# A graph convolution on one core: row one-hots of a count made on ScalarE as steps, a mending transfer over 128 partitions, and two orders moved

## The chip, the cores and the metric

The kernel runs on one core of a Trainium2 chip. The metric is device time in microseconds from the first to the last instruction of the slowest core, here the only one. The change is judged by medians of several runs.

## The reference

Two edge-conditioned graph convolutions with a maximum over incoming edges, then a residual and a layer norm. There are 50,000 nodes with 96 features, 50,000 edges sorted by their target `dst`, and 32 features on each edge.

```python
def conv(x, src, dst, edge_attr, W_msg, W_edge, W_root, b):
    msg = x[src] @ W_msg + edge_attr @ W_edge
    agg = segment_max(msg, dst, num_segments=50000)
    agg = where(isneginf(agg), 0, agg)          # nodes without edges
    return agg + x @ W_root + b
c1 = leaky_relu(conv(x,  src, dst, edge_attr, W1_msg, W1_edge, W1_root, b1))
c2 = leaky_relu(conv(c1, src, dst, edge_attr, W2_msg, W2_edge, W2_root, b2))
out = layernorm(x + c2)                          # per node, eps 1e-5, no scale or shift
```

## The kernel before, in words

Edges and nodes are cut into 98 groups of 512 (`GROUPS`, `GROUP`; 128 partitions times `U` = 4; the last has 336). Every engine runs a loop over the groups written out in full, and the only order between engines is that of semaphores; on one engine the order of the code holds. There are three stages with a barrier between them.

**Stage one**, one group of edges a step. POOL (GpSimd) gathers `x[src]` with four indirect transfers (L399) into one of 8 slots (`SLOTS`); it may be 8 groups ahead of TensorE's transposes (L430). ScalarE copies the transposed rows (`feat`, L644), TensorE multiplies them by the message weights (L439), DVE (VectorE) runs a maximum over equal targets forward (L227) and backward (L232), TensorE transposes back (L448), ScalarE copies that out (L651) and stores it as `near`. ScalarE also copies edge features into the gathered tile (L636) and stores `feat` for stage two.

Beside this, stage one counts how many edges each node has. The count is a 128 x 392 histogram in PSUM: for each of 400 steps (`HT`) the product of a one-hot of the row code and a one-hot of the column code (L456). They come in 50 batches of 8 steps (`BATCH_AT`, in groups 6 to 59). DVE makes both: `rows_hot`, one comparison of 125 x 1024 elements a batch (L543), and `cols_hot`, eight of 125 x 392 (L546). TensorE takes the batch one group later. Between groups 61 and 62 `finish_counts` turns the counts into prefix sums and tables. From group 62 on, one **lookup** a group finds in these tables the last edge of each `src` node (ScalarE `src_hot` L196, TensorE L208, DVE L216): 36 in stage one (`LOOKUP_A`), the other 62 in stage two (`LOOKUP_B`).

**Stage two**, again per group of edges, gathers from `near` with the looked-up indices (four indirect transfers, L766), forms layer one's output for the source nodes, and makes the second layer's messages and maxima; rows go to the array `both`. A segment that crosses a group border has its maximum in two parts. So DVE works out, for the 97 borders (`CUTS`), which row of `both` has the whole value (`patch_from`) and where it belongs (`patch_to`).

**Stage three**, per group of nodes. POOL first waits until all of `both` is stored, gathers 97 rows (`patch`, L1033), scatters them back (L1037), and after that gathers the nodes' rows, two indirect transfers a group (L1021). Meanwhile SP loads `x` (L996; `XS` = 28 buffers, up to 8 loads under way) and TensorE and ScalarE transpose and copy it (L1052, L1199) for the first 18 groups (`AHEAD`). For each group ScalarE zeroes rows of nodes without edges (`clear_empty`, L1190, four instructions, two groups ahead), scales (`bias`, L1206; `scale`, L1213) and normalizes a quarter (L1230); DVE does the leaky relus (L1105, L1112), statistics and the rest of the norm; TensorE the products. In ScalarE's order of a group, `clear_empty` of group g+2 stands ahead of `bias` of group g.

## Time and profile before

| | us |
|---|---|
| median of 3 runs (1411.29 to 1415.25) | 1413.28 |
| time of the profiled execution | 1410.87 |
| its span, first to last instruction | 1409.1 |
| busy: PE, DVE, ACT, POOL | 1114.8, 1149.0, 740.2, 1011.0 |
| stage one | 0 to about 518 |
| stage two | about 518 to 1021 |
| stage three | about 1019 to 1409 |

Busy time is the time in which an engine had an instruction of the profile in work; issuing an indirect transfer counts as busy on POOL, issuing other transfers counts for no engine. Engines' rows that end with `[0.30 <-issue]` waited that long for nothing that the profile shows.

### The profile page before, as it was taken

Reading aid. Unit: us, or ns where it says so; the run is one execution under the profiler, and the core shown is the slowest. Engines: PE = TensorE matmul, PEld = TensorE weight load, DVE = VectorE, ACT = ScalarE, POOL = GpSimd, SP = SyncE. Lnnn points to the kernel's source line nnn. Section 1 sums busy time; section 2 is a strip of 40 time slices with the busy share of each in tenths; the row PEclk is TensorE's granted clock in tenths of the full one; section 3 lists DMA queues with packets and bytes.
Section 4 is the critical chain, followed back from the end, with each engine's and each line's share of the span. In section 5 each row is a group of like instructions: output and inputs, shape, how many; then the busy total and the mean of one; then the engine's idle time right before and its main releaser. Section 6 shows DMA issues by size and latency. Waiting matters only on the chain.

```text
span 1409.1 us, 22536 instructions
## 1 busy us (share of the span) xinstructions
PE 1114.8 (79%) x6096; PEld 718.7 (51%) x6096; DVE 1149.0 (82%) x3320; ACT 740.2 (53%) x1669; POOL 1011.0 (72%) x1048
## 2 busy tenths in 40 slices
PE   3777777775887848878877869888669999999995
PEld 1444444443665635555545445555246666666653
DVE  4799899997887757777778878877608999999998
ACT  1222222222655534444444435444259999999985
POOL 7777777777777757777777777777447777777762
PEclk9999899997999888999999989999879999999998
DMA  7556556554777656878787777777577777777662
GB/s 154 169 156 168 146 156 166 157 169 115 220 212 201 178 151 192 241 225 241 222 246 215 226 218 235 229 229 218 169 213 207 224 222 223 222 220 221 175 176 91
DMA packets 228097, 275.50 MB, mean 196 GB/s; under 512 B 95551, under 2 KB 168519, under 8 KB 227972
## 3 DMA queue, kind: packets, MB, share of 16 engines
q1 hardware_dynamic: 146602, 113.44, 27.6%
q0 software_dynamic: 38176, 77.02, 24.3%
q10 hardware_dynamic: 43194, 83.59, 15.8%
q8 instruction: 51, 0.84, 0.2%
q14 instruction: 74, 0.61, 0.2%
HBM read 171.09 MB, written 102.82 MB: 194 GB/s over the span
## 4 chain that ended last, share of the span: by engine, by line
DVE 14%; PE 10%; ACT 10%; DMA 10%; POOL 9%; issue 9%; ACTq 1%; SPq 0%; POOLq 0%; DVEq 0%
POOL item_b L766 9%; DMA item_b<-near,index_b 7%; ACT item_n L1190 3%; PE messages_b L793 3%; PE picked L208 3%; DVE c L1105 2%; DVE result L1149 2%; ACT biased L1206 2%; DVE stats L1119 2%; PE pre_b L783 2%; DVE y L982 2%; DVE c L1112 2%; PE pre_b L779 1%; ACT x_cols L1199 1%; PE rows_tb L801 1%
## 5 line engine op out<-in xcount | busy, mean ns | idle before, releaser
L399 POOL DMA_INDIRECT item<-in_x,src_all x392 | 383.8, 979 | 121.9 <-issue 118.4
L766 POOL DMA_INDIRECT item_b<-near,index_b x392 | 370.4, 945 | 129.0 <-issue 106.4
L1021 POOL DMA_INDIRECT item_n<-both,pair_first x196 | 200.5, 1023 | 61.0 <-issue 35.5
L227 DVE TENSOR_TENSOR_SCAN messages_b<-bars,messages_b 96x512 f32<-96x512 bf16 x98 | 125.8, 1284 | 95.7 <-PE messages_b L793 94.4
L227 DVE TENSOR_TENSOR_SCAN messages<-bars,messages 96x512 f32<-96x512 bf16 x98 | 125.9, 1285 | 72.1 <-issue 47.9
L208 PE MATMUL picked<-high,src_hot 128*128 128x196 bf16 x784 | 166.6, 263 | 10.6 <-DVE unused L216 10.6
L208 PE MATMUL picked<-low,src_hot 128*128 128x196 bf16 x784 | 164.8, 262 | 0.0
L914 ACT ACTIVATE lower_b<-pre_b,bias_low 96x512 f32<-96x512 f32 x98 | 66.9, 682 | 179.0 <-PE pre_b L783 178.3
L456 PE MATMUL hist<-cols_hot,rows_hot 125*128 125x392 bf16 x400 | 107.1, 397 | 55.5 <-DVE cols_hot L546 55.4
L1190 ACT ACTIVATE item_n<-item_n,filled 128x192 f32<-128x192 f32 x392 | 144.8, 441 | 10.3 <-DMA item_n<-both,pair_first 10.3
L216 DVE SCALAR_TENSOR_TENSOR unused<-iota,src_col,picked 128x196 bf16<-128x196 int16 x392 | 143.7, 402 | 0.5 <-PE picked L208 0.5
L196 ACT ACTIVATE src_hot<-src_row,row_of 128x512 bf16<-128x512 bf16 x196 | 130.1, 712 | 16.9 <-ACT feat L644 11.0
L651 ACT ACTIVATE rows_both<-rows_t 128x384 f32<-128x384 f32 x98 | 47.9, 489 | 169.9 <-PE rows_t L448 169.2
L783 PE MATMUL pre_b<-ident,item_b 128*96 128x128 f32 x392 | 66.5, 296 | 83.9 <-DMA item_b<-near,index_b 83.7
L1080 PEld LDWEIGHTS pre<-root,c 97*128 97x128 f32 (+1 forms) x784 | 94.8, 191 | 70.7 <-DVE c L1105 70.2
L783 PEld LDWEIGHTS pre_b<-ident,item_b 128*96 128x96 f32 x392 | 44.2, 133 | 158.3 <-DMA item_b<-near,index_b 136.2
L1080 PE MATMUL pre<-root,c 97*128 97x96 f32 (+1 forms) x784 | 110.4, 284 | 17.4 <-DVE c L1105 17.4
L439 PE MATMUL messages<-feat,w 128*96 128x512 f32 x196 | 114.3, 667 | 10.9 <-ACT feat L644 10.9
L232 DVE TENSOR_TENSOR_SCAN back<-bars,messages 96x512 f32<-96x512 bf16 x98 | 118.1, 1205 | 1.9 <-DVE messages L227 0.5
L232 DVE TENSOR_TENSOR_SCAN back_b<-bars,messages_b 96x512 f32<-96x512 bf16 x98 | 118.1, 1206 | 0.1
L779 PE MATMUL pre_b<-feat_b,root 96*96 96x512 f32 x196 | 102.9, 607 | 17.8 <-DMA feat_b<-src_side 17.8
L793 PE MATMUL messages_b<-feat_b,w 128*96 128x512 f32 x196 | 111.7, 654 | 4.1 <-DVE feat_b L834 4.0
(142 smaller groups left out, 2266.3 us busy)
## 6 DMA issues: line engine op xcount, KB each, us to landing
both<-rows_both ACTq DMA_DIRECT2D x97, 384.0 KB, 3.9
src_side<-feat ACTq DMA_DIRECT2D x97, 256.0 KB, 2.6
feat_b<-src_side SPq DMA_DIRECT2D x97, 256.0 KB, 4.4
near<-rows_both ACTq DMA_DIRECT2D x97, 192.0 KB
rows_both<-near SPq DMA_DIRECT2D x97, 192.0 KB
xs<-in_x SPq DMA_DIRECT2D x97, 192.0 KB, 3.1
out<-result SPq DMA_DIRECT2D x97, 192.0 KB, 3.1
src_row<-src_rows SPq DMA_DIRECT2D x98, 128.0 KB, 4.1
```

Source lines behind the costliest of these rows:

```text
L196: last = nc.scalar.activation(src_hot[m.pair][:, k, :], src_row[m.quad][:, :], ACT.Sign, bias=row_of[:, k:k + 1])
L208: last = nc.tensor.matmul(picked[:, u, 0:COLS2], src_hot[m.pair][:, k, u:GROUP:U], part[:, k:GROUPS:ROWS2, :], start=(k == 0 and part is h ...
L216: last = nc.vector.scalar_tensor_tensor(out=unused[:, u, :], in0=iota[:, 0:COLS2], scalar=src_col[:, bass.ds(m.index * U + u, 1)], in1=pic ...
L227: return nc.vector.tensor_tensor_scan(found, bars[:, bass.ds(g.start, g.width)], found, first, ALU.add, ALU.max)
L232: return nc.vector.tensor_tensor_scan(back[g.pair][:, 0:g.width][:, ::-1], bars[:, bass.ds(g.start + 1, g.width)][:, ::-1], messages[g.pai ...
L399: p.indirect_dma_start(item[g.slot][0:g.parts, u, 0:D], None, x[:, :], bass.IndirectOffsetOnAxis(ap=src_all[0:g.parts, g.index * U + u:g.i ...
L766: nc.gpsimd.indirect_dma_start(item[g.slot][0:g.parts, u, :], None, near[:, :], bass.IndirectOffsetOnAxis(ap=index[g.slot][0:g.parts, u:u ...
L783: last = nc.tensor.matmul(pre[g.pair][:, u:g.width:U], item[g.slot][0:g.parts, u, :], ident[0:g.parts, 0:g.parts], start=False, stop=(u == ...
L793: nc.tensor.matmul(messages[g.pair][:, 0:g.width], w2[:, :], feat[g.slot][:, 0:g.width], start=True, stop=True).then_inc(messages_ready, 1)
L1021: nc.gpsimd.indirect_dma_start(item[g.index % ITEMS][0:g.parts, 2 * h:2 * h + 2, :].rearrange("p u d -> p (u d)"), None, both[:, :], bass. ...
L1080: last = nc.tensor.matmul(to[0:g.parts, u, :], c1[g.pair][:, u, 0:g.parts], root2[:, :], start=False, stop=(u == U - 1))
L1190: last = s.activation(item[g.index % ITEMS][0:g.parts, u, :], item[g.index % ITEMS][0:g.parts, u, :], ACT.Copy, scale=filled[0:g.parts, ba ...
```

## The change

1. **Row one-hots become steps, made by ScalarE.** `rows_hot` and its eight constants `iota_rows` go. ScalarE writes `rows_step` = sign(row code + 0.5 - column) with eight `Sign` instructions a batch, 125 x 128 each, after it has stored `feat` of the group. The histogram then holds sums of signs. In `finish_counts` one more matmul with a new constant `row_after` shifts it by a row, DVE subtracts and halves. The constant costs a memset on DVE and two `affine_select` on POOL in the first microseconds.
2. **Mending over 128 partitions.** `patch`, `patch_from` and `patch_to` get 128 rows; the 31 new ones copy row 0 to rows of `both` that nobody reads. DVE fills them at the start of stage two, ahead of two memsets for which SP waits.
3. **Fewer x loads beside it.** SP holds x load 12 back until the mending is done. `AHEAD` goes from 18 to 12, `XS` from 28 to 22.
4. **First biases ahead of clearing**, for groups 0, 1 and 2 of stage three.
5. **Two lookups move from stage one to stage two**: 34 and 64, the latter spread as `91*m//64`.

```diff
-LOOKED1 = GROUPS - COUNTED
+LOOKED1 = GROUPS - COUNTED - 2
-AHEAD = 18
-XS = 28
+AHEAD = 12
+XS = 22
-LOOKUP_B = {3 * m // 2: LOOKED1 + m for m in range(COUNTED)}
+LOOKUP_B = {91 * m // 64: LOOKED1 + m for m in range(GROUPS - LOOKED1)}
-        patch_from = sb("patch_from", [CUTS, 1], i32)
-        patch_to = sb("patch_to", [CUTS, 1], i32)
-        patch = sb("patch", [CUTS, 2 * D])
+        patch_from = sb("patch_from", [P, 1], i32)
+        patch_to = sb("patch_to", [P, 1], i32)
+        patch = sb("patch", [P, 2 * D])
...
+                            p.affine_select(out=row_after[:, :], in_=row_after[:, :], compare_op=ALU.not_equal, fill=1.0,
+                                            base=-1, pattern=[[-1, P]], channel_multiplier=1).then_inc(half_made, 1)
+                            pool.wait_ge(half_made, 1)
+                            p.affine_select(out=row_after[:, :], in_=row_after[:, :], compare_op=ALU.not_equal, fill=-1.0,
+                                            base=1 - P, pattern=[[1, P]], channel_multiplier=P).then_inc(ident_ready, 1)
...
+                        pe.wait_ge(rows_step_ready, b.index + 1)
                         for k in range(HSTEPS):
                             pe.wait_ge(hot_ready, b.index * HSTEPS + k + 1)
-                            last = nc.tensor.matmul(hist[:, :], rows_hot[b.pair][:, :, k], cols_hot[b.pair][:, k, :],
+                            last = nc.tensor.matmul(hist[:, :], rows_step[b.pair][:, k, :], cols_hot[b.pair][:, k, :],
...
+                        pe.wait_ge(copied, 1)
+                        nc.tensor.matmul(hist[:, :], row_after[:, :], counts[:, :, :], start=True, stop=True)\
+                            .then_inc(counts_shifted, 1)
...
-                    for k in range(HSTEPS):
-                        v.tensor_copy(iota_rows[:, :, k], iota[0:HP, 0:P])
+                    v.tensor_copy(iota_row[:, :], iota[0:HP, 0:P]).then_inc(codes_ready, 1)
...
-                        codes = row_code[:, bass.ds(b.index * HSTEPS, HSTEPS)]
-                        v.tensor_tensor(rows_hot[b.pair][:, :, :], iota_rows[:, :, :],
-                                        codes.unsqueeze(1).broadcast_to([HP, P, HSTEPS]), ALU.is_equal)
...
+                        dve.wait_ge(counts_shifted, 1)
+                        flat = counts[:, :, :].rearrange("p g u -> p (g u)")
+                        chain(v.tensor_tensor(flat, flat, hist[:, :], ALU.subtract))
+                        chain(v.tensor_scalar(flat, flat, 0.5, None, ALU.mult))
...
+                    def rows_steps(b):
+
+                        if b.back(2):
+                            act.wait_ge(hot_used, b.index - 1)
+                        for k in range(HSTEPS):
+                            column = b.index * HSTEPS + k
+                            last = s.activation(rows_step[b.pair][:, k, :], iota_row[:, :], ACT.Sign,
+                                                bias=row_code[:, column:column + 1], scale=-1.0)
+                        last.then_inc(rows_step_ready, 1)
+
                     def body(g):
                         features(g)
                         store_features(g)
+                        if g.index in BATCH_AT:
+                            rows_steps(Group(BATCH_AT[g.index]))
...
+                    v.memset(patch_from[:, :], 0).then_inc(cuts_cleared, 1)
+                    dve.wait_ge(place_ready, 1)
+                    v.tensor_copy(patch_to[:, :], pad_i[:, :]).then_inc(cuts_cleared, 1)
...
+                    if g.index == AHEAD:
+                        sp.wait_ge(patched, 32)
...
+                    if g.index < 3:
+                        bias(g)
                     if g.on(2):
                         clear_empty(g.on(2))
-                    bias(g)
+                    if g.index >= 3:
+                        bias(g)
```

The order of instructions changes most at three places. The first is DVE in stage one, at a group that counts (`messages` and `back` are the two maxima). Before:

```order
39 L227 SCALAR_TENSOR_TENSOR messages<-bars,messages 96x512
40 L543 TENSOR_TENSOR rows_hot<-iota_rows,row_code 125x1024
41 L546 TENSOR_SCALAR cols_hot<-iota,col_code 125x392 x8
42 L232 SCALAR_TENSOR_TENSOR back<-bars,messages 96x512
43 L227 SCALAR_TENSOR_TENSOR messages<-bars,messages 96x512
```

And of the change:

```order
36 L227 SCALAR_TENSOR_TENSOR messages<-bars,messages 96x512
37 L555 TENSOR_SCALAR cols_hot<-iota,col_code 125x392 x8
38 L232 SCALAR_TENSOR_TENSOR back<-bars,messages 96x512
39 L227 SCALAR_TENSOR_TENSOR messages<-bars,messages 96x512
40 L555 TENSOR_SCALAR cols_hot<-iota,col_code 125x392 x8
```

The comparison of 1024 elements between the two kinds of work is gone. ScalarE has in its place, per counted group, before:

```order
48 L644 ACTIVATE feat<-item_t 128x512
49 L661 DMA src_side<-feat 128x512
50 L636 ACTIVATE item<-attr_in 128x4x32
51 L651 ACTIVATE rows_both<-rows_t 128x384
52 L656 DMA near<-rows_both 128x384
```

And of the change, from the store of `feat` on:

```order
62 L674 DMA src_side<-feat 128x512
63 L683 ACTIVATE rows_step<-iota_row,row_code 125x128 x8
64 L649 ACTIVATE item<-attr_in 128x4x32
65 L664 ACTIVATE rows_both<-rows_t 128x384
66 L669 DMA near<-rows_both 128x384
67 L657 ACTIVATE feat<-item_t 128x512
```

Eight `Sign` now stand ahead of the copy of edge features and of the copy of the maxima. The third place is ScalarE at the start of stage three, before:

```order
994 L1199 ACTIVATE x_cols<-x_t 96x512 x18
995 L1190 ACTIVATE item_n<-item_n,filled 128x192 x12
996 L1206 ACTIVATE biased<-pre_0,bias_low 96x512
997 L1199 ACTIVATE x_cols<-x_t 96x512
998 L1190 ACTIVATE item_n<-item_n,filled 128x192 x4
999 L1206 ACTIVATE biased<-pre_1,bias_low 96x512
```

And of the change:

```order
1044 L1230 ACTIVATE x_cols<-x_t 96x512 x12
1045 L1221 ACTIVATE item_n<-item_n,filled 128x192 x8
1046 L1237 ACTIVATE biased<-pre_0,bias_low 96x512
1047 L1221 ACTIVATE item_n<-item_n,filled 128x192 x4
1048 L1230 ACTIVATE x_cols<-x_t 96x512
1049 L1237 ACTIVATE biased<-pre_1,bias_low 96x512
```

Six copies of x have left the part ahead of the loop, and the first bias stands behind the clearing of two groups, not of three.

## Rows read from the trace of the kernel before

**Rows 1.** POOL in groups by line, 62 to 320 us (busy, mean ns | idle, releasers).

```profile
L399 POOL DMA_INDIRECT item<-in_x,src_all x199 | 198.1, 995 | 60.6 <-issue 60.6
...
L543 DVE TENSOR_TENSOR rows_hot<-iota_rows,row_code 125x1024 bf16<-125x1024 bf16 x46 | 30.8, 670 | 0.0
```

**Rows 2.** The same view, 356 to 500 us, without the count.

```profile
L399 POOL DMA_INDIRECT item<-in_x,src_all x116 | 109.5, 944 | 35.4 <-issue 34.8 <-PE item_t L430 0.6
```

**Rows 3.** POOL in groups by line, middle stage, 517 to 1010 us.

```profile
L766 POOL DMA_INDIRECT item_b<-near,index_b x392 | 370.4, 945 | 129.0 <-issue 106.4 <-ACT index_b L906 19.5 <-PE pre_b L783 3.0
```

**Rows 4.** Timeline, one counted group (start, length in us).

```profile
97.55 1.20 POOL L399 DMA_INDIRECT item<-in_x,src_all  x1 [0.30 <-issue]
...
98.40 0.67 DVE L543 TENSOR_TENSOR rows_hot<-iota_rows,row_code 125x1024 bf16<-125x1024 bf16 x1
...
98.99 2.06 DVE L546 TENSOR_SCALAR cols_hot<-iota,col_code 125x392 bf16<-125x392 int16 x8
```

**Rows 5.** Timeline of ScalarE (ACT, ACTq its queue) in counted groups and one lookup.

```profile
98.71 0.60 ACT L644 ACTIVATE feat<-item_t 128x512 f32<-128x512 f32 x1 [0.48 <-ACT rows_both L651]
...
99.34 0.33 ACTq L661 DMA_DIRECT2D src_side<-feat  x1
...
99.77 0.31 ACT L636 ACTIVATE item<-attr_in 128x128 f32<-128x128 f32 x1 [0.46 <-ACT feat L644]
...
484.66 1.33 ACT L196 ACTIVATE src_hot<-src_row,row_of 128x512 bf16<-128x512 bf16 x2 [0.46 <-ACT feat L644]
```

**Rows 6.** Timeline of the first microseconds, DVE and POOL.

```profile
13.88 2.51 DVE L532 CAST iota_rows<-iota 125x128 bf16<-125x128 int16 x8
...
14.43 2.08 POOL L399 DMA_INDIRECT item<-in_x,src_all  x1 [0.30 <-issue]
...
16.52 0.30 POOL L407 TENSOR_SCALAR_AFFINE_SELECT before<-before 128x128 f32<-128x128 f32 x1
```

**Rows 7.** Timeline after the count, and near the end of stage one.

```profile
350.29 1.12 PE L430 MATMUL item_t<-ident,item 128*128 128x128 f32 x4 [2.45 <-DVEq L609]
...
369.34 0.94 POOL L399 DMA_INDIRECT item<-in_x,src_all  x1 [0.30 <-issue]
...
505.93 0.66 PE L430 MATMUL item_t<-ident,item 128*128 128x128 f32 x4 [0.43 <-DMA item<-in_x,src_all]
```

**Rows 8.** Start of the last stage: chain of waits, transfers issued 1020 to 1042 us, timeline.

```profile
1022.40 10.57 DMA patch<-both,patch_from
...
1033.26 8.78 DMA both<-patch,patch_to
...
xs<-in_x SPq DMA_DIRECT2D x28, 192.0 KB, 4.6
...
1042.85 0.98 POOL L1021 DMA_INDIRECT item_n<-both,pair_first  x1 [7.40 <-DMA both<-patch,patch_to]
...
1047.22 1.49 ACT L1190 ACTIVATE item_n<-item_n,filled 128x192 f32<-128x192 f32 x4 [7.76 <-DMA item_n<-both,pair_first]
```

**Rows 9.** Timeline of ScalarE, first groups of the last stage.

```profile
1052.14 1.49 ACT L1190 ACTIVATE item_n<-item_n,filled 128x192 f32<-128x192 f32 x4 [0.94 <-DMA item_n<-both,pair_first]
...
1055.34 1.49 ACT L1190 ACTIVATE item_n<-item_n,filled 128x192 f32<-128x192 f32 x4 [0.66 <-DMA item_n<-both,pair_first]
```

**Rows 10.** Busy time (PE, PEld, DVE, ACT, POOL): the counting stretch, the last stage.

```profile
48.00:332.00 284.00, 216.09 (x949) 125.77 (x947) 259.29 (x559) 75.86 (x163) 217.58 (x219) 0.98 0.58 159
...
1100.00:1200.00 100.00, 96.53 (x563) 65.46 (x563) 96.14 (x439) 95.86 (x254) 72.71 (x71) 1.00 0.75 223
```

**Rows 11.** Chain of waits, last stage (start, length).

```profile
1198.37 0.57 ACT biased L1206
...
1205.48 0.57 ACT biased L1206
...
1340.76 0.58 ACT biased L1206
...
1347.59 0.58 ACT biased L1206
```

More of the change, by code:

```diff
@@ L261, in build_gnn @@
                 minus_first = sb("minus_first", [P, P])
+                row_after = sb("row_after", [P, P])
                 dst_i = sb("dst_i", [HP, HT], i32)
@@ L272, in build_gnn @@
                 code_c = sb("code_c", [HP, HT], i32)
-                row_code = sb("row_code", [HP, HT], bf16)
+                row_code = sb("row_code", [HP, HT])
                 col_code = sb("col_code", [HP, HT])
-                iota_rows = sb("iota_rows", [HP, P, HSTEPS], bf16)
-                rows_hot = [sb(f"rows_hot{n}", [HP, P, HSTEPS], bf16) for n in range(2)]
+                iota_row = sb("iota_row", [HP, P], bf16)
+                rows_step = [sb(f"rows_step{n}", [HP, HSTEPS, P], bf16) for n in range(2)]
                 cols_hot = [sb(f"cols_hot{n}", [HP, HSTEPS, COLS], bf16) for n in range(2)]
@@ L295, in build_gnn @@
                 hot_ready, hot_used = sem("hot_ready"), sem("hot_used")
+                codes_ready, rows_step_ready, copied, counts_shifted = (sem("codes_ready"), sem("rows_step_ready"),
+                                                                        sem("copied"), sem("counts_shifted"))
+                half_made = sem("half_made")
                 counted, sums_ready, row_sums = sem("counted"), sem("sums_ready"), sem("row_sums")
@@ L369, in _ @@
                     load_bars(Group(GROUPS - 1))
-                    for j in range(GROUPS - ROWS_AFTER, GROUPS):
+                    for j in range(GROUPS - ROWS_AFTER, max(LOOKUP_A) + 1):
                         load_src_row(sp, Group(LOOKUP_A[j] + 4))
@@ L404, in body @@
                         if g.index == 1:
-                            pool.wait_ge(made, 5)
+                            pool.wait_ge(made, 6)
                             p.affine_select(out=before[:, :], in_=before[:, :], compare_op=ALU.is_gt, fill=0.0,
@@ L513, in _ @@
                     v.memset(ones[:, :], 1.0).then_inc(made, 1)
-                    for tile in (next_row, first_row, minus_first):
+                    for tile in (next_row, first_row, minus_first, row_after):
                         v.memset(tile[:, :], 0.0).then_inc(made, 1)
@@ L521, in _ @@
                     chain(v.tensor_scalar(code_c[:, :], dst_i[:, :], U - 1, None, ALU.bitwise_and))
-                    chain(v.tensor_copy(row_code[:, :], code_a[:, :]))
+                    chain(v.tensor_scalar(row_code[:, :], code_a[:, :], 0.5, None, ALU.add))
                     chain(v.tensor_tensor(col_code[:, :], code_b[:, :], code_c[:, :], ALU.add))
@@ L571, in finish_counts @@
                         dve.wait_ge(hot_used, HT // HSTEPS)
-                        chain(v.tensor_copy(counts[:, :, :], hist[:, :].rearrange("p (g u) -> p g u", u=U)))
+                        v.tensor_copy(counts[:, :, :], hist[:, :].rearrange("p (g u) -> p g u", u=U)).then_inc(copied, 1)
+                        dve.wait_ge(counts_shifted, 1)
+                        flat = counts[:, :, :].rearrange("p g u -> p (g u)")
+                        chain(v.tensor_tensor(flat, flat, hist[:, :], ALU.subtract))
+                        chain(v.tensor_scalar(flat, flat, 0.5, None, ALU.mult))
                         v.tensor_reduce(row_sum[:, :], counts[:, :, :], AX.X, ALU.add).then_inc(row_sums, 1)
@@ L676, in _ @@
                     place_attr(Group(1))
+                    act.wait_ge(codes_ready, 1)
                     def first_hot():
@@ L736, in load_near @@
                             .then_inc(near_loaded[g.quad], 16)
-                    sp.wait_ge(cuts_cleared, 3)
+                    sp.wait_ge(cuts_cleared, 5)
                     whole = CUTS * GROUP
@@ L882, in find_cuts @@
                         chain(v.tensor_tensor(starts[:, :], starts[:, :], last_first[0:CUTS, :], ALU.mult))
-                        v.tensor_tensor(patch_to[:, :], starts[:, :], pad[:, :], ALU.add).then_inc(patch_ready, 1)
+                        v.tensor_tensor(patch_to[0:CUTS, :], starts[:, :], pad[:, :], ALU.add).then_inc(patch_ready, 1)
                         dve.wait_ge(spread_ready, 1)
@@ L886, in find_cuts @@
                         chain(v.tensor_reduce(next_first[:, :], later[:, :], AX.X, ALU.min))
-                        v.tensor_scalar(patch_from[:, :], next_first[0:CUTS, :], float(EDGES), None, ALU.add)\
+                        v.tensor_scalar(patch_from[0:CUTS, :], next_first[0:CUTS, :], float(EDGES), None, ALU.add)\
                             .then_inc(patch_ready, 1)
+                    v.memset(patch_from[:, :], 0).then_inc(cuts_cleared, 1)
+                    dve.wait_ge(place_ready, 1)
+                    v.tensor_copy(patch_to[:, :], pad_i[:, :]).then_inc(cuts_cleared, 1)
                     v.memset(dst_g[:, :], 0).then_inc(cuts_cleared, 1)
                     v.memset(dst_p[:, :], 0).then_inc(cuts_cleared, 1)
-                    dve.wait_ge(cuts_cleared, 2)
+                    dve.wait_ge(cuts_cleared, 4)
                     v.memset(dst_p[0:1, 0:1], -1).then_inc(cuts_cleared, 1)
```

2 lines of the change are left out of this document (1 added, 1 removed).

## The prediction

> **What bounds the kernel now.** I read the groups by line for POOL first, because four indirect transfers a group look like a fixed pace. In the counting stretch, 199 of them are busy 198.1 us and idle 60.6 us, and all the idle time is "issue": POOL waits for no one [rows 1]. After the count the only wait is 0.6 us for TensorE's transposes [rows 2]. In stage two 392 transfers take 370.4 us, and of 129.0 us idle all but 22.5 is issue; those 22.5 lie at the stage's borders and in its first groups [rows 3]. So stages one and two are as long as POOL needs to issue 392 transfers each, and what DVE, ScalarE and TensorE save there is worth nothing unless it makes POOL faster. Then the timeline around the border to stage three: POOL waits for the mending gather, 10.57 us, and the mending scatter, 8.78 us, one after the other in the chain of waits, while 28 x loads go out in the same 22 us [rows 8]. Last the busy times: in 100 us of stage three TensorE is busy 96.5, DVE 96.1 and ScalarE 95.9, so there all three are full and in lockstep [rows 10].
>
> **The count on ScalarE.** The decisive reading is a small one. An indirect transfer takes 995 ns on POOL in the counting stretch and 944 ns after it [rows 1, 2]. In one group the timeline shows why: the transfer at 97.55 lasts 1.20 us, and ends inside DVE's comparison of 1024 elements that starts at 98.40; under the eight `cols_hot` that follow at 98.99 nothing of that kind stands [rows 4]. The same picture comes back in most groups that count. Sum: (995 - 944) ns x 199 = 10.1 us in a stretch with 46 of the 50 comparisons [rows 1, 2]; for 50 it is 10.1 x 50/46 = 11.0 us. I take 10.5, because a few long transfers stand at no comparison. From below the bound is 0 (the comparison is not the cause), from above 11.5. POOL does not wait for anybody, so the whole sum comes off the end of stage one.
>
> The Trainium skill bears on this, in "SBUF — State Buffer", section "Who interferes with whom": it infers that a `tensor_tensor` with both inputs in SBUF takes only the read side of the port pair that DVE shares with GpSimd, and so does not hold up descriptor generation, while copies, casts and `tensor_scalar` can. By that rule the comparison would cost POOL nothing and `cols_hot`, which stays, would be the suspect. The traces here speak the other way, since the long transfers end in the comparison and not in `cols_hot`; the sum goes by the rows.
>
> At the start, the transfer that runs beside DVE's eight casts of `iota_rows` lasts 2.08 us [rows 6], against 0.944 [rows 2]. Seven of the eight casts go: -1.0. POOL gets two more selects, 0.30 each by the row at 16.52 [rows 6], the second behind a wait for the first: +0.6 (0.5 to 0.9). Net -0.4. Stage one in all: -10.9.
>
> What hides ScalarE's new work: two `Sign` of 512 elements with the same kind of operands take 1.33 us, 0.67 each; a copy of 128 elements (edge features, 0.31) is 0.29 shorter than one of 512 (`feat`, 0.60) [rows 5], which makes 0.37 or so an upper end. Four instructions in a row of 192 elements take 1.49 us, 0.37 each [rows 9], and 64 elements fewer are worth 0.05 by the same copies: 0.32. I take 0.33, 2.7 us a batch. The stretch of 284 us holds 219 transfers on POOL (as many groups as a quarter of it, 55), and ScalarE is busy 75.9 us [rows 10]: 1.4 a group, with two issues of 0.33 [rows 5] 2.05. Together 4.7 us in a group that counts. POOL's pace without the long transfers is (0.944 + 0.30) x 4 = 4.98 us. So ScalarE fits, with 0.3 us to spare. DVE, 259.3 us now [rows 10], falls by 50 x 0.67 to 226, 4.1 a group. The histogram's matmuls need the same columns and wait for `cols_hot` as now.
>
> Between groups 61 and 62 DVE and TensorE pause for the prefix sums. A matmul, a subtraction and a halving over 392 columns come in, about 2.5 us by estimate: some 0.5 us each for the two DVE operations and 1.5 us for the matmul and the waits. Cover: group 62 is transposed at 350.29 to 351.41, and POOL first needs that slot for group 70, at 369.34 [rows 7], 17.9 us later. TensorE then catches up; at 505.93 it waits for data again [rows 7], so 2.5 us more pass unseen. Without that cover they would be lost one for one. For the same reason the two lookups out of stage one give nothing: the last groups already wait for gathers. In stage two they are 64 beside 62 in 98 groups, on engines that POOL waits for only at the start [rows 3]: 0. DVE's two small instructions ahead of SP's wait in stage two delay first loads by about 0.2 us, and POOL starts without these: 0.
>
> **The mending.** A stage-three gather of twice the bytes over 128 partitions occupies POOL for 0.98 us and the second of the first group lands by 1047.22, 3.1 us after its own start (1042.85 + 0.98 + 0.30 = 1044.13) [rows 8]. The mending gather of 97 rows takes 10.57 us from start to landing [rows 8], though it is smaller. Two things differ: the shape, and that 28 x loads of 192 KB go out beside it. The change touches both. With 128 rows and only 12 loads, which at the present pace (28 in 22 us) are through near 1029, I put the gather at 4.5 us (3.1 to 7) and the scatter, almost alone, at 3.7 (3 to 6). The mending ends near 1022.40 + 4.5 + 0.3 + 3.7 = 1030.9 instead of 1033.26 + 8.78 = 1042.04: -11.1 us (-13 to -6.5). This is on the path: POOL's next transfer starts 0.8 us after it [rows 8].
>
> What is late next: SP now issues x loads 12 to 21 at the moment when the first node gathers go out, ten loads of 192 KB. Their landing was 3.1 us alone. I add +1.0 (0 to 3). x load 12 is needed only after the first group's product, some 6 us later.
>
> **First biases.** The clearing of groups 2 and 3 waits 0.94 and 0.66 us for gathers [rows 9]. A bias of 0.57 [rows 11] fits into each gap, but later clearings are again held by arrivals or by a full ScalarE: -0.6 (0 to -1.5).
>
> **AHEAD 12.** Once no x copies are left in the loop, two groups take 6.83 us (1340.76 to 1347.59) instead of 7.11 (1198.37 to 1205.48) [rows 11]. That fast part shortens from 18 to 12 groups: 6 x 0.14 = +0.8 us (up to 3.5 if each of six copies of 0.58 cost its time). The loads stay 10 groups ahead of their use, as 28 - 18 = 22 - 12.
>
> **Sum.** -10.9 - 11.1 + 1.0 - 0.6 + 0.8 = -20.8 us. The profiled execution took 1410.87 and would take 1390.1. It lies 2.4 us under the median of 1413.28, so for the median I say 1392.5.
>
> **The rivals.** (a) The long transfers stay or move: the effect comes from the start of DVE's work after a scan, whatever it is, and `cols_hot` inherits it. For it: comparison and `cols_hot` always follow each other closely, so an effect of one is easily put down to the other. Against: `cols_hot` runs over whole transfers unharmed [rows 4]. Then 10.5 us are not gained: 1403. The rule of the Trainium skill above would lead to this time too. Chance 0.08.
>
> (b) The mending gains little, because the x loads were its cost and twelve of them still cover the gather, and the ten held back slow the first node gathers by 3 us: gain 11.1 becomes 6.5, cost 1.0 becomes 3: 1399. For it: the gather starts some 2 us after the loads, and the twelve last until about 1029. Chance 0.10.
>
> (c) Slower: ScalarE becomes the bound of the count. With p for one `Sign`, 55 groups with 50 batches need 55 x 2.05 + 400 p; POOL needs 55 x 4.98 = 274. At my 0.33 that is 245. Above p = 0.40 ScalarE falls behind, and up to about 15 us of that vanish in POOL's cover at group 70. The kernel is slower than before only once 400 p + 113 - 274 - 15 exceeds 20.8, from p = 0.49 on. At p = 0.55 it ends at 1392.5 + 44 = 1436. For it: `Sign` was measured at 512 elements only, and a bias operand may carry fixed time that the copies lack. Against: the upper end worked out above, 0.37, stays below 0.40. Chance 0.04.
>
> (d) The change does less than it says in both places, within 0.3% (4.2 us) of before: it needs (a) and (b) with more contention. Chance 0.03.
>
> **How the numbers follow.** My forecast, 1392.5, has 0.75: its own range is 1387 to 1398, by the bounds of the mending, of the long transfers and of the x loads. The range that I give, 1385 to 1400, takes in (b) and leaves (a), (c) and (d) out. A measurement of this kernel tells about 0.3% from no change. Faster by more than that: forecast, (a) and (b), 0.93, and 0.01 of (c); within it (d), 0.03; slower the other 0.03 of (c).
>
> **What the profile after would show.** POOL's indirect transfers in the count at 945 to 955 ns on the mean, none at 1.20; stage one's last gather some 11 us earlier; ScalarE's eight `Sign` in under 3 us, with waits left; POOL without a wait for transposes around group 70. Mending gather and scatter under 5 us each, the x loads in two bursts. The first bias ahead of the third clearing. The prediction is wrong if transfers stay long beside `cols_hot`, if POOL waits for TensorE in the count, or if the first node gathers land later than 5 us.

## The result and the profile after

| | before | changed |
|---|---|---|
| median | 1412.63 us (1411.29 to 1415.25, 4 runs) | 1395.21 us (1394.15 to 1398.49, 4 runs) |
| ratio to before | 1 | 0.9881 [0.9866, 0.9895] |
| span of the profiled execution | 1409.1 us | 1392.4 us |

The kernel is faster by 17.4 us, 20.8 were forecast; the median lies 2.7 us above the 1392.5 of the forecast and inside its range. Measured again later (e12 below), the same kernel took 1399.91 us, 13.0 us less than the kernel before beside it: inside the range of 1385 to 1400 by 0.1 us. So the gain is 13 to 17 us. To see where the difference of the two spans, 16.7 us, came from, I cut both at events that stand in both traces.

| stretch, by the events that end it | before, us | changed, us | difference | forecast |
|---|---|---|---|---|
| start to the last gather of stage one | 507.95 | 501.95 | -6.0 | -10.9 |
| to the first gather of stage two | 11.43 | 12.16 | +0.7 | 0 |
| to the start of the mending gather | 503.0 | 501.8 | -1.2 | 0 |
| to the first node gather | 20.45 | 8.67 | -11.8 | -11.1 |
| to the first clearing (ScalarE, `item_n`) | 4.37 | 6.95 | +2.6 | +1.0 |
| to ScalarE's table load, its last one | 16.67 | 15.01 | -1.7 | -0.6 |
| to the end | 345.2 | 345.9 | +0.7 | +0.8 |

The third stretch should be the same work; over all the kernels it lies between 501.8 and 505.6, so about 4 us of a single trace are no one's merit or fault. The 0.7 us of the second stretch were not forecast and stay unexplained: e1, which has the old count and so not the longer pause, shows 12.02 there.

The groups by line, 62 to 320 us, answer to [rows 1]:

```profile
L403 POOL DMA_INDIRECT item<-in_x,src_all x204 | 196.5, 963 | 62.2 <-issue 62.2
...
L683 ACT ACTIVATE rows_step<-iota_row,row_code 125x128 bf16<-125x128 bf16 x376 | 115.0, 388 | 19.2 <-ACT feat L657 19.2
```

The mean of a POOL transfer fell from 995 ns to 963, not to 944; without the count, 350 to 495 us, it is as before [rows 2]:

```profile
L403 POOL DMA_INDIRECT item<-in_x,src_all x117 | 110.4, 944 | 35.7 <-issue 34.4 <-PE item_t L439 1.2
```

Between 48 and 328 us 48 transfers took over 1.0 us before, and 19 do so now. What a long one looks like, and what a harmless one, stands in the timeline (start, length in us):

```profile
93.58 2.44 ACT L683 ACTIVATE rows_step<-iota_row,row_code 125x128 bf16<-125x128 bf16 x8 [0.42 <-ACT feat L657]
...
97.40 2.22 DVE L555 TENSOR_SCALAR cols_hot<-iota,col_code 125x392 bf16<-125x392 int16 x8
98.07 0.94 POOL L403 DMA_INDIRECT item<-in_x,src_all  x1 [0.30 <-issue]
...
186.67 1.92 DVE L555 TENSOR_SCALAR cols_hot<-iota,col_code 125x392 bf16<-125x392 int16 x8
186.83 1.88 POOL L403 DMA_INDIRECT item<-in_x,src_all  x1 [0.30 <-issue]
```

The eight `Sign` take 2.44 us; the forecast had 2.7. Where `cols_hot` begins 0.67 us ahead of a transfer, the transfer takes 0.94 us. Where it begins 0.16 us ahead, the transfer takes 1.88 us, as long as `cols_hot`: twice its time. Other batches in that same place did little harm, as the numbers behind e12 show.

The busy times (PE, PEld, DVE, ACT, POOL, then granted clock), answering to [rows 10]:

```profile
48.00:332.00 284.00, 222.75 (x958) 115.55 (x956) 236.03 (x515) 192.71 (x568) 216.03 (x224) 0.92 0.59 163
...
1090.00:1190.00 100.00, 96.56 (x565) 65.63 (x565) 95.98 (x437) 95.84 (x255) 72.70 (x71) 1.00 0.76 223
```

ScalarE went from 75.9 to 192.7 of 284 us and still has a third free; stage three stays full on three engines. POOL's start and the two cover places, from the timeline, answer to [rows 6, 7]:

```profile
14.15 0.26 DVE L544 CAST iota_row<-iota 125x128 bf16<-125x128 int16 x1
...
14.70 0.94 POOL L403 DMA_INDIRECT item<-in_x,src_all  x1 [0.30 <-issue]
...
344.88 1.11 PE L439 MATMUL item_t<-ident,item 128*128 128x128 f32 x4 [2.45 <-DVEq L622]
```

Then the chain of waits through the mending, and the timeline behind it, against [rows 8]:

```profile
1015.89 5.12 DMA patch<-both,patch_from
...
1021.28 2.47 DMA both<-patch,patch_to
...
1024.56 0.98 POOL L1052 DMA_INDIRECT item_n<-both,pair_first  x1 [2.27 <-DMA both<-patch,patch_to]
...
1031.51 1.49 ACT L1221 ACTIVATE item_n<-item_n,filled 128x192 f32<-128x192 f32 x4 [4.96 <-DMA item_n<-both,pair_first]
```

10.57 us became 5.12 and 8.78 became 2.47. But the first clearing, which began 4.37 us after the first node gather, now begins 6.95 us after it.

### The profile page after: what moved, and what is told of

Its sections match the earlier page's. It is cut to its first block, busy times and chain, and to the rows that moved or that the text cites. A ratio compares the mean times of both kernels' runs of the same rounds, so it can differ in the third digit from the quotient of the medians.

```text
span 1392.4 us, 22956 instructions
## 1 busy us (share of the span) xinstructions
PE 1112.0 (80%) x6098; PEld 705.7 (51%) x6098; DVE 1119.0 (80%) x3268; ACT 852.4 (61%) x2069; POOL 1002.1 (72%) x1050
## 2 busy tenths in 40 slices
DMA packets 227619, 275.55 MB, mean 198 GB/s; under 512 B 95041, under 2 KB 168039, under 8 KB 227492
## 4 chain that ended last, share of the span: by engine, by line
DVE 14%; POOL 10%; ACT 10%; PE 10%; issue 9%; DMA 9%; ACTq 0%; SPq 0%; POOLq 0%; DVEq 0%
POOL item_b L792 10%; DMA item_b<-near,index_b 7%; ACT item_n L1221 4%; PE messages_b L819 3%; PE picked L208 2%; DVE c L1136 2%; DVE result L1180 2%; ACT biased L1237 2%; DVE stats L1150 2%; PE pre_b L809 2%; DVE c L1143 2%; DVE y L1011 2%; ACT x_cols L1230 1%; PE pre_b L805 1%; DVE mean_var L1158 1%
## 5 line engine op out<-in xcount | busy, mean ns | idle before, releaser
L403 POOL DMA_INDIRECT item<-in_x,src_all x392 | 376.6, 961 | 122.3 <-issue 118.1
L439 PE MATMUL item_t<-ident,item 128*128 128x128 f32 x392 | 70.0, 307 | 81.2 <-DMA item<-in_x,src_all 61.7
L683 ACT ACTIVATE rows_step<-iota_row,row_code 125x128 bf16<-125x128 bf16 x400 | 122.3, 388 | 20.4 <-ACT feat L657 20.4
L657 ACT ACTIVATE feat<-item_t 128x512 f32<-128x512 f32 x98 | 58.4, 596 | 120.5 <-PE item_t L439 112.8
```

Source lines behind the costliest of these rows:

```text
L403: p.indirect_dma_start(item[g.slot][0:g.parts, u, 0:D], None, x[:, :], bass.IndirectOffsetOnAxis(ap=src_all[0:g.parts, g.index * U + u:g.i ...
L683: last = s.activation(rows_step[b.pair][:, k, :], iota_row[:, :], ACT.Sign, bias=row_code[:, column:column + 1], scale=-1.0)
```

## The experiments

Each ratio is against the kernel before, run beside it. Three sets were measured together, each on one chip: e1 to e4, e5 to e8, e9 to e12; the change stood alone. The kernel before came out at 1411.8 to 1412.9 us in every set. "Mean" is that of a POOL transfer in the counting stretch, "long" the number of transfers over 1.0 us between 48 and 328 us.

| kernel | median, us | ratio | mean, ns | long |
|---|---|---|---|---|
| change, first measured | 1395.21 | 0.9881 [0.9866, 0.9895] | 963 | 19 |
| e1, old count | 1402.88 | 0.9930 [0.9904, 0.9956] | 993 | 53 |
| e2, 128 rows alone | 1397.78 | 0.9899 [0.9879, 0.9918] | 964 | 20 |
| e3, hold alone | 1407.32 | 0.9960 [0.9946, 0.9974] | 973 | 26 |
| e4, biases late | 1397.76 | 0.9888 [0.9866, 0.9909] | 972 | 23 |
| e5, unused, two inputs | 1397.38 | 0.9891 [0.9869, 0.9914] | 975 | 54 |
| e6, unused, one input | 1393.96 | 0.9867 [0.9843, 0.9891] | 970 | 27 |
| e7, reversed `cols_hot` | 1396.13 | 0.9880 [0.9856, 0.9904] | 968 | 34 |
| e8, loads staggered | 1392.10 | 0.9863 [0.9835, 0.9890] | 961 | 13 |
| e9, input from PSUM | 1515.01 | 1.0712 [1.069, 1.0734] | 946 | 0 |
| e10, e8 with `cols_hot` early | 1398.65 | 0.9894 [0.9875, 0.9912] | 957 | 16 |
| e11, lookups as before | 1400.16 | 0.9901 [0.9882, 0.9919] | 979 | 39 |
| e12, change again | 1399.91 | 0.9905 [0.9888, 0.9923] | 977 | 37 |

**e1: the count as before, all else changed.**

```diff
-                            last = s.activation(rows_step[b.pair][:, k, :], iota_row[:, :], ACT.Sign,
-                                                bias=row_code[:, column:column + 1], scale=-1.0)
+                        v.tensor_tensor(rows_hot[b.pair][:, :, :], iota_rows[:, :, :],
+                                        codes.unsqueeze(1).broadcast_to([HP, P, HSTEPS]), ALU.is_equal)
```

> The count as before (the comparison of 1024 elements on DVE, no Sign steps), every other part of the change kept. Theory A, stage one gained only what POOL's transfers became shorter: the mean transfer in the count goes back from 963 to 995 ns, stage two starts some 5 to 6 us later than in the changed kernel, and the time is 1400 to 1402 us. Rival, the count's move gained nothing by itself and stage one is shorter for another reason (the two lookups): the transfers are 963 ns as in the changed kernel, and the time stays at 1395 us.

```profile
L399 POOL DMA_INDIRECT item<-in_x,src_all x199 | 197.7, 993 | 60.7 <-issue 60.7
```

Mean and long transfers are those of before, and the last gather of stage one starts at 507.67 us (before 507.95, change 501.95). So the count is what moved, and it is worth 5.7 us by the traces of e1 and of the change's first measurement, 3.9 by e12's (503.82). Over all the kernels with the new count but e9 that gather starts between 499.13 and 504.48 us, 3 to 9 us ahead of e1; e8, which changes nothing in stage one, has it at 499.65.

**e2 and e3: the mending's two halves apart.** e2 has 128 rows but sends its x loads as before; e3 has the 12 and 10 loads but 97 rows.

```diff
# e2
-AHEAD = 12
-XS = 22
+AHEAD = 18
+XS = 28
...
-                    if g.index == AHEAD:
-                        sp.wait_ge(patched, 32)
# e3
-        patch = sb("patch", [P, 2 * D])
+        patch = sb("patch", [CUTS, 2 * D])
```

> The mending over 128 partitions, but x loads as before (28 at once, 18 groups ahead, none held back). Theory A, the shape is the cost: 97 rows take long because of how they are cut, so with 128 rows gather and scatter take together 9 us or less even beside the loads, and the time is at most 2 us from the changed kernel's 1395. Theory B, the loads are the cost: gather 8 to 10 and scatter 6 to 8 us, and the time is 1401 to 1404 us.

> x loads held back as in the changed kernel, but 97 rows mended. Theory A, the shape is the cost: the issue on POOL lasts 2.1 us as before and gather and scatter take together 15 us or more, time 1403 us or more. Theory B, the loads are the cost: together 9 to 10 us, time 1396 to 1398 us. If both matter, each about half: 12 us together and 1399 us.

The chain of waits, first e2, then e3 with its timeline:

```profile
1016.27 4.89 DMA patch<-both,patch_from
...
1021.44 5.24 DMA both<-patch,patch_to
```

```profile
1017.96 9.82 DMA patch<-both,patch_from
...
1028.08 7.58 DMA both<-patch,patch_to
...
1017.96 2.14 POOL L1061 DMA_INDIRECT patch<-both,patch_from  x1 [12.54 <-DMA both<-rows_both]
```

From the start of the mending gather to the first node gather: before 20.45 us, hold alone 18.5, 128 rows alone 11.2, both 8.7 (8.4 to 9.7 over the other kernels with both). The shape is the cost, 9 to 10 us of nearly 12; the hold gives 1.5 to 3, in e2 against the change all of it in the scatter (5.24 against 2.47). Gather and scatter of e2 take 10.1 us together, a little more than the 9 expected.

What differs in the shape stands in the packets of the software queue, which POOL's transfers use. Before, in 1022 to 1034 us, which holds the packets of the mending gather alone (packets, MB, share of the DMA engines' time):

```profile
q0 software_dynamic: 288, 0.08, 3.8%
```

Of these 288 packets 16 have 4608 bytes (six rows each), one has 768, the last row, 240 have only 24, and 31 have 4. The scatter of 97 rows has the same 288. The gather of 128 rows has 48 packets: 16 of 4608 bytes, 16 of 1536 and 16 of 4. So the 97 rows too move in large packets; what they have on top are the small ones. More time also passes from the start of the gather to its first packet: 4.6 us before and 4.2 in e3, 3.0 in the change and 2.9 in e2. How much of the cost is the making of these packets and how much their transport was not separated.

With 97 rows POOL also needs 2.14 us to issue either transfer, and 0.95 to 1.01 with 128. In e2 the first clearing comes 7.14 us after the first node gather starts, with no loads held back: the loads lie beside that gather either way once the mending is short.

**e4: every first bias behind the clearing.**

```diff
-                    if g.index < 3:
-                        bias(g)
...
-                    if g.index >= 3:
-                        bias(g)
+                    bias(g)
```

> The changed kernel with bias behind clearing for the first three groups too. The traces say that the first biases gave 1.7 us instead of the predicted 0.6, because the gathers now land later and leave longer gaps. If so, the table load of ScalarE in stage three starts 1.5 to 2 us later, counted from the landing of the mending scatter, and the time is 1396 to 1398 us. Rival, the gap would be filled by other work anyway: 0 to 0.6 us later, and 1395 us.

From the first clearing to the table load 15.7 us, against 15.0 in the change and 14.9 to 16.1 in the other kernels with the bias first and the loads not spread out. So the order is worth 0.7 us at most, and that isn't told from nothing. Where the other part of the 1.7 us comes from, e8 and e10 show: they have the bias first too, but their first clearing begins 4.3 us after the node gather, as before, and this stretch is 16.5 and 16.7 us, as before (16.67). The stretch is short where its start is late. What counts is the sum of both, from the first node gather to the table load: 21.0 us before, 22.0 in the change.

**e5 and e6: one unused DVE operation ahead of each batch of `cols_hot`.** Outputs are unchanged; e5 adds a comparison of two SBUF operands over 784 elements, e6 a sum over 392 of one operand. Both last about half a microsecond.

```diff
# e5
+                        v.tensor_tensor(unused[0:HP, :, :].rearrange("p (a b) c -> p a (b c)", a=2),
+                                        src_code[:, 0:COLS].unsqueeze(1).broadcast_to([HP, 2, COLS]),
+                                        bar[:, 0:COLS].unsqueeze(1).broadcast_to([HP, 2, COLS]), ALU.is_equal)
# e6
+                        v.tensor_reduce(total[0:HP, 0:1], bar[:, 0:COLS], AX.X, ALU.add)
```

> The changed kernel with one unused comparison of two bf16 tensors in SBUF (784 elements, about 0.4 us) on DVE ahead of the eight cols_hot of each batch. Theory A, a comparison with two SBUF inputs holds up POOL: transfers that fall on it get longer again, the mean in the count rises from 963 to 975 ns or more, and the time by 2 to 6 us. Rival (also what the Trainium skill infers), such a comparison does not hold up the making of descriptors: the mean stays at 963 ns within 5, and the time at 1395 us. The position of DVE's work against POOL's shifts by 0.4 us, so a change of the mean alone is weighed against the next run.

> The same with an unused sum of 392 elements, one input, of about the same length. Theory A: DVE's time alone does nothing to POOL, so no transfer ends inside the sum prolonged, the mean is 955 to 970 ns, and the time 1395 us. Rival, it is the shift of cols_hot by 0.4 us that moves POOL's mean in the run before: then this run shows the same mean as that one.

The timelines, e5 and e6:

```profile
105.62 1.20 POOL L403 DMA_INDIRECT item<-in_x,src_all  x1 [0.30 <-issue]
...
106.60 0.55 DVE L554 TENSOR_TENSOR unused<-src_code,bar 125x784 bf16<-125x784 bf16 x1
```

```profile
96.70 0.95 POOL L403 DMA_INDIRECT item<-in_x,src_all  x1 [0.32 <-issue]
...
97.54 0.53 DVE L554 TENSOR_REDUCE total<-bar 125x1 f32<-125x392 bf16 x1
```

I counted the operations that began 0.55 to 1.15 us into a POOL transfer: in e5 19 of 21 made it longer than 0.98 us, in e6 none of 35. Long transfers rose to 54 in e5. That is the forecast's first claim shown: a comparison of two SBUF operands at the end of a transfer holds POOL, and DVE's being busy is not enough. Whether it is the reading does not follow: the two operations also differ in what they write, 784 elements against one. The mean of e5, 975 ns, says nothing by itself, since the change without the extra operation has 977 in e12; its 54 long transfers are more than the 39 that any kernel with the new count and without it shows. In time e5 lies only about 3 us above e6, and the intervals overlap: the traces decide here, not the medians.

**e7: `cols_hot` with a negative step.**

```diff
-                            v.tensor_scalar(cols_hot[b.pair][:, k, :], iota[0:HP, :],
+                            v.tensor_scalar(cols_hot[b.pair][:, k, ::-1], iota[0:HP, ::-1],
```

> The changed kernel with input and output of cols_hot read and written backwards, the same work, so that DVE can't take several elements a step. Theory A, what is left of the long transfers (22 over 1.0 us) comes from cols_hot in its fast form: then the mean transfer in the count falls to 944 to 948 ns and hardly any is over 1.0 us. Rival, they come from DVE's work of any form: 960 ns or more. In both cases cols_hot takes 3.3 us or more a batch instead of 1.95, DVE and TensorE become the bound of the count, POOL waits for slots, and the time rises by 10 to 40 us; only the transfers' own lengths are compared.

The expectation has its premise wrong. Read and written backwards one `cols_hot` took 322 ns, against 322 to 330 in the other kernels, and the time did not rise. So the experiment took nothing from `cols_hot` and tells nothing of the question.

**e8: x loads 13 to 21 one by one.** Each waits until an earlier group's node gather has landed.

```diff
+                    if AHEAD < g.index < XS:
+                        early = Group(g.index - AHEAD - 1)
+                        sp.wait_ge(gathered[early.slot], (early.round + 1) * 16 * PAIRS)
```

> The changed kernel with x loads 13 to 21 each held back until the node gather nine to one groups further is in (load 13 after gather 0, load 14 after gather 1, and so on). Theory A, the first node gathers land late (6.95 us from the first issue to the first clearing, 4.37 before) because ten x loads go out at the same moment: 4.4 to 5.2 us here, and the time 1 to 2.5 us shorter, 1393 to 1394. Rival, the gathers are late for another reason (their own first fetches): 6.5 us or more and 1395 us.

```profile
1023.33 0.98 POOL L1055 DMA_INDIRECT item_n<-both,pair_first  x1 [2.37 <-DMA both<-patch,patch_to]
...
1027.67 1.49 ACT L1224 ACTIVATE item_n<-item_n,filled 128x192 f32<-128x192 f32 x4 [2.34 <-DMA item_n<-both,pair_first]
```

4.34 us from the node gather to the first clearing, as before the change (4.37), instead of 6.95. To the table load it is 20.9 us, against 22.0 in the change and 22.5 in e12: of 2.6 us won, 1.1 to 1.6 stay. This kernel has the lowest median of all, but its interval overlaps those of the change, and its stage one, which is the change's, happened to end 2.3 us earlier. That the spread loads shorten the run is shown by the trace of this place, not by medians.

**e9: the input of `cols_hot` from PSUM.** The same numbers are held as f32 in PSUM, copied there once; the rest is the change.

```diff
-                            v.tensor_scalar(cols_hot[b.pair][:, k, :], iota[0:HP, :],
+                            v.tensor_scalar(cols_hot[b.pair][:, k, :].rearrange("p (a c) -> p a c", a=2),
+                                            picked[0:HP, 0:2, 0:COLS2],
```

> The changed kernel with cols_hot reading its column numbers as f32 from PSUM instead of int16 from SBUF, the same results. Theory A, what is left of long transfers on POOL comes from cols_hot reading SBUF in its fast form, when a batch begins up to half a microsecond ahead of a transfer: with PSUM as source the mean transfer in the count is 944 to 949 ns and none of the 19 to 34 over 1.0 us remains, apart from a few at other work. Rival, any DVE work does it: 960 to 975 ns. cols_hot gets longer by 0.1 to 0.2 us each (392 elements one by one), so that DVE and TensorE may become the bound of the count and the time may rise by up to 50 us; only the transfers' lengths are compared.

Groups by line, 62 to 320 us, and one row of the busy times:

```profile
L403 POOL DMA_INDIRECT item<-in_x,src_all x161 | 152.2, 946 | 106.1 <-PE item_t L439 53.6 <-issue 52.5
...
L557 DVE TENSOR_SCALAR cols_hot<-picked,col_code 125x392 bf16<-125x392 f32 x250 | 135.4, 610 | 0.0
```

```profile
100.00:400.00 300.00, 242.52 (x693) 102.01 (x692) 251.89 (x373) 141.57 (x416) 163.66 (x174) 0.67 0.41 115
```

No transfer is long and the mean is 946 ns: what was left of them hung on `cols_hot` as it reads its int16 operand from SBUF. Place, type and speed of the operand changed together here, so which of the three does it is open. The price is a `cols_hot` of 610 ns instead of some 325. POOL now waits 53.6 us for TensorE, and TensorE's granted clock is 0.67 on the mean over these 300 us (0.91 in the change), between its levels of 1.2 and 2.4 GHz. The loss against e12, 115 us, was more than twice what I allowed; how much of it is DVE's and how much the clock's I did not separate.

**e10: e8 with `cols_hot` ahead of the forward scan.** **e11: the lookups as before.** **e12: the change once more.**

```diff
# e10: in the body of DVE's stage one
+                        if g.index in BATCH_AT:
+                            one_hots(Group(BATCH_AT[g.index]))
...
-                        if g.index in BATCH_AT:
-                            one_hots(Group(BATCH_AT[g.index]))
# e11
-LOOKED1 = GROUPS - COUNTED - 2
+LOOKED1 = GROUPS - COUNTED
```

> The kernel with staggered x loads, and cols_hot of a batch ahead of the forward maximum of its group instead of behind it. The work is the same, but DVE begins it while it would wait for messages, and the batch stands elsewhere against POOL's transfers. Theory A, position decides: the mean transfer in the count moves from 961 ns, to 945 to 955 if batches now begin elsewhere than 0.2 to 0.5 us ahead of a transfer, and stage one ends 1 to 3 us earlier, time 1390 to 1391; or it moves up to 980 if more of them begin there, time up to 1395. Rival, position does not matter: 961 ns within 3, time 1392 us.

> The changed kernel with 36 lookups in stage one and 62 in stage two, as before. The prediction put the move at 0: TensorE waits for gathers at the end of stage one anyway. Then POOL's last transfer of stage one and the start of stage two lie as far apart as in the changed kernel (12.2 us) within 0.3, and the time is 1395 us. Rival, the longer pause of the prefix sums is not caught up without the two lookups: the distance grows by 1 to 4 us, and the time is 1396 to 1399.

> The changed kernel once more, on the chip of the three runs above, to compare with the staggered loads and to see how much the long transfers differ between executions of one kernel. Theory: 1394 to 1397 us, and 4 to 6 us of long transfers in the count. If staggering the loads is what made the earlier run 3 us shorter, this run stays above it.

e10: mean 957 and 16 long transfers, against 961 and 13 in e8; the profiled spans are 1390.0 and 1390.1, while the median is 6.5 us above e8's and above all that I expected. (The profiled run of e10 was its fastest of five by 3.7 us.) The other place is no remedy, and medians of sets measured at different times can't be set side by side: e12, the change itself, came out 4.7 us higher than at first, above the 1394 to 1397 expected. Beside it e10, with the loads spread out, is 1.3 us shorter, and the intervals overlap.

e11: from the last gather of stage one to the first of stage two 12.73 us, against 12.16 and 12.26 in the change. The distance was expected to stay within 0.3 us and grew by 0.5 to 0.6; over all the kernels with the two lookups moved it is 11.8 to 12.3. So the two lookups are worth 0.5 to 0.9 us by this one trace. The times of e11 and e12, run beside each other, can't be told apart.

e12, groups by line, 62 to 320 us:

```profile
L403 POOL DMA_INDIRECT item<-in_x,src_all x202 | 197.3, 977 | 61.6 <-issue 61.6
```

The same kernel, 37 long transfers instead of 19, and a last gather of stage one 1.9 us later. So how many are long varies from one execution to the next. Over the eight traces with `cols_hot` from SBUF in this place and nothing added (the change, e2, e3, e4, e7, e8, e11, e12) I sorted the 400 batches of `cols_hot` by where they begin: some 120 begin 0.1 to 0.5 us ahead of a transfer and prolong it by 0.21 us on the mean, up to 0.96; some 100 begin within 0.1 us of its start and prolong it by 0.01 to 0.02; other places cost 0 to 0.05.

The place alone doesn't decide. Of the 62 batches that begin 0.14 to 0.18 us ahead, 41 leave the transfer at 1.00 us or less, 15 stretch it to some 1.4 and 6 to some 1.9; those that begin 0.27 to 0.29 us ahead stretch none of 15. In the first of these places the length of the batch tells the cases apart: the 29 that last under 1.94 us all have a transfer of over 1.0 us among the next two, the 33 longer ones none. Over all 400 batches the same holds for the short ones (88 of 88), while 92 of the 312 longer ones have such a transfer too. So it looks as if DVE or POOL gives way in that place; what decides which is open.

Before the change and in e1, the comparison that began 0.7 us or more into a transfer prolonged it in 72 cases of 72, by 0.25 us on the mean, and `cols_hot` behind it then always began with the next transfer, its harmless place.

## Why the prediction was right, and where not

The time lies in the range, but two of the three signs that the prediction named for being wrong came true: transfers stay long beside `cols_hot` (19 and 37 of them), and the first node gathers land later than 5 us (a clearing 6.95 us after their start). That the sum came near is owed in part to chance: stage one fell short of its 10.9 us by 4.9 (6.8 by e12's trace), while the stretch that should be the same work gave 1.2 and the mending 0.7. In the second measurement of the same kernel, 1399.91 us, the time lies outside the 1387 to 1398 that the forecast called its own.

**The long transfers, the term of -10.5, measured some -4 to -6 in the change's two traces: the step that was mis-sized.** Its first half holds: the comparison held POOL (e1, e5, e6), and without it those transfers are gone. The second, "under the eight `cols_hot` nothing of that kind stands", was read correctly from [rows 4] and taken too far. `cols_hot` was harmless in the place that the comparison gave it. With the comparison gone it begins elsewhere, now and then just ahead of a transfer, and prolongs that (the row at 186.83; e9). Rival (a), "`cols_hot` inherits it", was right in part: about half of the gain was kept back. The Trainium skill, "SBUF — State Buffer", section "Who interferes with whom", was right that a `tensor_scalar` can hold up descriptor generation; its inference that a two-input `tensor_tensor` can't does not carry over to these transfers, by 19 of 21 in e5. (An indirect transfer also takes its row numbers, `src_all`, from SBUF; no run separates that from the making of descriptors.) I let one finding decide for both.

**The start, -0.4.** The transfer of 2.08 us [rows 6] takes 0.94 now, and two selects came in; POOL's gathers go on at 17.83 us after them, at 17.71 before. It came out near nothing, +0.1: the transfer gained 1.1 us but began 0.3 us later, and from its end to POOL's next gather 2.2 us pass instead of 1.2. The two selects with their wait cost 1.0 us, not 0.6.

**ScalarE** had room: 0.29 us from start to start for a `Sign` by the 2.44 us of eight, not 0.33. Rival (c) is out by far. **The pause** between groups 61 and 62 stayed covered: group 62 is transposed by 346 us, POOL needs the slot at 363.4, and it waits 1.2 us for TensorE in the whole stretch behind it.

**The mending, -11.1, measured -11.8** (-10.8 to -12.0 over the other kernels with both halves). Right in the sum; in its parts gather 5.12 (4.5 said) and scatter 2.47 (3.7 said). I had left open which of shape and loads was the cost. It is the shape by four fifths (e2, e3). Rival (b) is out.

**The x loads beside the first node gathers, +1.0, measured +2.6**, near the upper end. The mechanism is the one named, and e8 takes it away. I charged it to the hold; but e2 shows 7.14 us with nothing held back. Once the mending is short, they overlap, held back in one burst or not; only spreading them helped.

**First biases, -0.6**: the stretch gained 1.7, but e4 shows that at most 0.7 of it is the order, and e8 and e10, back at 16.5 and 16.7 us with the biases first, show no gain at all. Together with the term above it is +0.9 us measured for +0.4 forecast. **AHEAD 12, +0.8**: 0.7, and e2, which keeps 18, has 345.1 us to the end as before (345.2), where the others have 345.9 to 346.1. The chain of waits has two groups in 7.12 us while x copies run, and in 6.82 after them, as before [rows 11]:

```profile
1195.18 0.57 ACT biased L1237
...
1202.30 0.57 ACT biased L1237
...
1344.51 0.59 ACT biased L1237
...
1351.33 0.58 ACT biased L1237
```

**Lookups, 0**: a gain of 0.5 to 0.9 us (e11).

What stays open is the stretch through stage two, where identical work differed by up to 4 us between traces, and why the change is 4.7 us slower at one time than at another, of which the later end of its stage one, with more long transfers, makes 1.9.

## What to carry to other kernels

When a trace shows an operation as harmless, ask whether its place or its kind makes it so: two operations that follow each other keep their places against a third engine, and taking one away moves the other. Where a queue engine of fixed pace bounds a stage, look at the distribution of its single durations, not at the mean: 48 transfers of over 1.0 us, most of them at 1.20, among 215 pointed to the cause. And try an indirect transfer over all 128 partitions, with rows that do nothing, before thinking of the traffic around it; only 97 and 128 rows were measured here. Last, measure the change more than once: the kernel before came out the same four times, the changed one did not.

## What the runs showed of the hardware

- An indirect transfer of 97 rows takes 9.8 to 10.6 us to land as a gather and 7.6 to 8.8 as a scatter, one of 128 rows of the same width 4.8 to 5.9 and 2.4 to 2.8 (5.2 in e2, beside the loads). A transfer of 97 rows has 288 packets, 240 of them of 24 bytes, one of 128 rows 48; the kernel with 128 rows has 510 fewer packets under 512 B (95,041 against 95,551). POOL takes 2.14 to 2.19 us to issue the first kind and 0.95 to 1.01 for the second.
- POOL's 0.94 us of issue are sensitive to DVE only in parts: to a two-operand comparison that begins 0.7 us or more into a transfer (72 of 72 before and in e1; 19 of 21 in e5 from 0.55 us on), and to `cols_hot` (int16 in SBUF to bf16) that begins 0.1 to 0.5 us ahead of it (0.21 us on the mean, but not each time), hardly when both start within 0.1 us (0.01 to 0.02).
- A batch of eight `cols_hot` at its shortest, under 1.94 us, always came with a stretched transfer (88 of 88 in eight traces).
- A reduction of one operand begun 0.55 to 1.15 us into a transfer did not hold POOL (0 of 35 in e6), nor did a `tensor_scalar` with its f32 operand in PSUM (e9: no long transfer, 946 ns on the mean).
- A negative step on both sides costs a `tensor_scalar` of 392 elements nothing (322 ns in e7 against 322 to 330); with f32 from PSUM it takes 610 (e9).
